# One signal per round of the expert loop, maxima by single heads, and the bias half by half

**Trace summary.** One profiled execution on the slowest core, in us unless ns is written; L12 is line 12 of the kernel. 1 busy time (PEld: TensorE's weight loads), 2 busy tenths in 40 slices (PEclk: granted clock), 3 DMA queues, 4 the chain that ended last, 5 costly groups with the idle time before them and its releaser, 6 DMA issues.

```text
span 686.5 us, 9329 instructions
## 1 busy us (share of the span) xinstructions
PE 499.0 (73%) x3008; PEld 264.5 (39%) x3008; DVE 473.9 (69%) x1257; ACT 318.9 (46%) x619; POOL 173.2 (25%) x206
## 2 busy tenths in 40 slices
PE   6768889999999989974729818459867585585340
PEld 2442322222222224443528716345453254585330
DVE  5987899898889746684827822849878265686242
ACT  2446567777777768632127614252520021574320
POOL 6251110000010000064440350450001527106235
PEclk9789999999999999995959956878989779699575
DMA  5015100366310300044137312010000123433222
GB/s 181 1 31 164 28 1 6 96 197 203 88 43 1 63 2 1 1 153 121 56 111 232 103 44 88 23 39 1 1 2 8 43 62 115 139 104 81 69 84 80
DMA packets 55510, 49.21 MB, mean 72 GB/s; under 512 B 5112, under 2 KB 47656, under 8 KB 55080
## 3 DMA queue, kind: packets, MB, share of 16 engines
q1 hardware_dynamic: 34840, 31.06, 15.1%
q0 software_dynamic: 4240, 9.45, 5.1%
q10 hardware_dynamic: 16384, 8.13, 4.0%
HBM read 25.85 MB, written 20.59 MB: 68 GB/s over the span
## 4 chain that ended last, share of the span: by engine, by line
PE 35%; DVE 24%; another core or an unknown queue 14%; ACT 10%; issue 8%; POOL 4%; DMA 2%; ACTq 1%; SPq 1%; POOLq 0%; DVEq 0%
DVE arena L895 8%; PE ps L842 7%; PE ps L832 6%; ACT arena L1397 5%; PE ps L786 3%; PE ps L1297 3%; POOL arena L1218 2%; ACT arena L1406 2%; PE ps L1273 2%; PE ps L1681 2%; POOL small L249 1%; DVE stat L257 1%; PE ps L202 1%; DVE arena L1945 1%
## 5 line engine op out<-in xcount | busy, mean ns | idle before, releaser
L965 ACT ACTIVATE arena<-ps 128x512 f32<-128x512 f32 x256 | 138.9, 601 | 52.2 <-PE ps L832 49.8
L895 DVE TENSOR_REDUCE arena<-ps 128x2 f32<-128x1024 f32 x112 | 131.9, 1219 | 14.8 <-PE ps L786 14.1
L1218 POOL DMA_INDIRECT arena<-rows_out,route x64 | 60.9, 952 | 127.9 <-DMA rows_out<-arena 108.5
L832 PE MATMUL ps<-arena 99*128 99x512 bf16 (+1 forms) x256 | 87.3, 390 | 2.6 <-ACT arena L965 1.1
L1202 POOL DMA_INDIRECT rows_in<-xl,route x64 | 62.6, 978 | 61.4 <-DVE route L1158 43.3
L842 PE MATMUL ps<-arena 128*32 128x512 f32 x512 | 68.9, 610 | 1.9 <-ACT arena L961 1.3
L1273 PE MATMUL ps<-w,arena 128*128 x248 | 37.6, 297 | 40.8 <-ACT arena L1387 35.2
L1446 DVE BATCH_NORM_STATS2 arena<-ps 128x6 f32<-128x128 f32 x124 | 27.1, 282 | 57.9 <-remote 35.0
L1297 PE MATMUL ps<-w,arena 128*128 x248 | 41.9, 323 | 23.8 <-ACT arena L1406 22.0
L249 POOL TENSOR_TENSOR small<-small,nhalf 128x8 f32<-128x8 f32 x11 | 18.2, 1659 | 137.4 <-DVE small L271 137.4
L1397 ACT ACTIVATE arena<-ps,route 128x128 f32<-128x128 f32 x124 | 46.5, 460 | 9.5 <-remote 7.2
(11 more groups left out here) (283 smaller groups left out, 846.6 us busy)
## 6 DMA issues: line engine op xcount, KB each, us to landing
arena<-rows_in SPq DMA_DIRECT2D x28, 256.0 KB, 3.7
rows_out<-arena ACTq DMA_DIRECT2D x28, 256.0 KB, 2.2
rows_in<-zerob SPq DMA_DIRECT2D x2, 1920.0 KB, 7.2
arena<-att_parts SPq DMA_DIRECT2D x40, 64.0 KB, 2.4
arena<-att_parts SPq DMA_DIRECT2D x18, 128.0 KB, 2.6
arena<-in_consts SPq DMA_DIRECT2D x2, 1024.0 KB
arena<-zerob SPq DMA_DIRECT2D x1, 2048.0 KB, 10.8
att_parts<-arena SPq DMA_DIRECT2D x6, 256.0 KB
```

The source lines that it names most:

```text
L832: pe.matmul(ps[:, score_bank(n), :], a_ks[rows, b, h0 + h4, i * P:(i + 1) * P], a_qs[rows, b, h0 + h4, half * 512:(half + 1) * 512], start ...
L895: nc.vector.tensor_reduce(negmax_of(o, keys)[:, h:h + 2, j], ps[:, bank:bank + 2, :], AX.X, ALU.max, negate=True).then_inc(a.mpu, 1)
L965: nc.scalar.activation(a_p[:, n % 16, :], ps[:, score_bank(n), :], ACT.Exp, scale=0.25).then_inc(a.ex, 1)
L1218: pool.indirect_dma_start(out=t_yg[:, b, k, j, :], out_offset=None, in_=rows_out[b], in_offset=bass.IndirectOffsetOnAxis(ap=r_slot[b][:, k ...
```

**Timings so far.**

- median of 3 runs: 689.07 us (688.93 to 692.99)
- the profiled execution: 688.3 us, span 686.5 us
- busy share of the span: TensorE 73%, VectorE 69%, ScalarE 46%, GpSimd 25%
- chain that ended last, by engine: TensorE 35%, VectorE 24%, another core or an unknown queue 14%, ScalarE 10%, issue 8%
- chain, by line: L895 (reduce of maxima) 8%, L842 (values) 7%, L832 (scores) 6%, L1397 (Gelu) 5%, L786 (maxima) 3%
- L786 in the span: 224 products, 43.7 us busy, mean 386 ns
- window 122 to 250 us: TensorE busy 120.76, VectorE 109.66, ScalarE 93.26 us; granted clock 1.00
- window 362 to 400 us (expert loop): TensorE busy 30.17, VectorE 29.14, ScalarE 25.15 us; granted clock 0.95

**Task.**

```python
x = x + 0.5 * ffn(layernorm(x))             # f0
x = x + attention(layernorm(x))             # 8 heads of 16, softmax(q k / 4) v, 1024 keys
x = x + 0.5 * ffn(layernorm(x))             # f2
x = x + 0.5 * experts(layernorm(x))         # m3
x = x + linear_attention(layernorm(x))
x = x + 0.5 * experts(layernorm(x))         # m5

def experts(x):                             # 16 experts, the 2 best of each row
    probs = softmax(x @ Wr + br)
    w, idx = top_k(probs, 2); w = w / w.sum(-1)
    h = gelu(layernorm(x @ W1 + b1) * g1 + be1)
    return sum_of_two(w * (h @ W2 + b2)[idx])
```

**Change tried.** Maxima: both halves of the keys for one head in one ring place, with 96 contraction rows (all six part products), not half of the keys for two heads on two groups of 64 rows (four part products); the join by a minimum goes. All heads use rows 0 to 98; the rows of ones are written by two DMAs, not by GpSimd. Expert loop: TensorE signals once, behind the last product of a round, and every reader waits for a count of rounds; rows are turned and copied one group further ahead, and ScalarE's order becomes Gelu, output copy, row copy, store. The second bias is signalled and added per half of x, and on GpSimd the root for the next layer norm stands behind six gathers of the second batch, not two.

```diff
-                        if o == 0:
-                            h, j, rows = h0 + k // 4, 4 * half + k % 4, MAIN[k // 4 % 2]
-                            for keys in range(2):
-                                ins = pe.matmul(ps[:, bank + keys, :], a_qs[rows, b, h, j * P:(j + 1) * P],
-                                                a_ks[rows, b, h, keys * 512:(keys + 1) * 512], start=True, stop=True)
-                        else:
-                            h, j, keys = max_pair(k)
-                            j += 4 * half
-                            for odd in range(2):
-                                ins = pe.matmul(ps[:, bank + odd, :], a_qs[MAIN[odd], b, h0 + h + odd, j * P:(j + 1) * P],
-                                                a_ks[MAIN[odd], b, h0 + h + odd, keys * 512:(keys + 1) * 512], start=True, stop=True)
+                        h, j = h0 + k // 4, 4 * half + k % 4
+                        for keys in range(2):
+                            ins = pe.matmul(ps[:, bank + keys, :], a_qs[0:96, b, h, j * P:(j + 1) * P],
+                                            a_ks[0:96, b, h, keys * 512:(keys + 1) * 512], start=True, stop=True)
                         ins.then_inc(a.mp, 1)
...
-                            if k == 15:
-                                dve.wait_ge(a.mpu, u + 1)
-                                nc.vector.tensor_tensor(negmax_of(o), negmax_of(o), negmax_of(o, 1), ALU.min).then_inc(a.joined, 1)
...
         def att_scalar_select(act, i):
             act.wait_ge(a.sp, i + 1)
-            if h % 2:
-                nc.scalar.activation(dst[64:128], ps[64:128, bank, :], ACT.Copy)
-                nc.scalar.activation(dst[0:32], ps[0:32, bank, :], ACT.Copy).then_inc(a.sel, 1)
-            else:
-                nc.scalar.activation(dst[0:96], ps[0:96, bank, :], ACT.Copy).then_inc(a.sel, 1)
+            nc.scalar.activation(select_of(i)[4], ps[0:96, SELECT_BANKS[i % 2], :], ACT.Copy).then_inc(a.sel, 1)
...
             for u in range(u0, last - LEAD):
                 hidden(u + LEAD)
-                if u + LEAD + 1 < last and u + LEAD + 1 != u0 + NGR:
-                    turn_in(u + LEAD + 1)
-                turn(u)
+                if u + LEAD + 2 < last:
+                    turn_in(u + LEAD + 2)
+                ins = turn(u)
                 if u == u0:
                     counts_read(pair[1])
                 else:
-                    out(u - 1)
-                if u + LEAD + 1 == u0 + NGR:
-                    turn_in(u + LEAD + 1)
+                    ins = out(u - 1)
+                ins.then_inc(t.made, 1)
...
             def gelu(u):
                 m, g = pair[(u - u0) // NGR], (u - u0) % NGR
-                act.wait_ge(t.zt, u + 1)
-                if u >= u0 + 2:
-                    act.wait_ge(t.y, u - 1)
+                act.wait_ge(t.made, turned(u))
...
             for u in range(u0, last - LEAD):
-                if u >= u0 + 2:
-                    store(u - 2)
-                if u + LEAD + 1 < last and u + LEAD + 1 != u0 + NGR:
-                    rows(u + LEAD + 1)
                 gelu(u)
                 if u > u0:
                     out_in(u - 1)
-                if u + LEAD + 1 == u0 + NGR:
-                    rows(u + LEAD + 1)
+                if u + LEAD + 2 < last:
+                    rows(u + LEAD + 2)
+                if u > u0 and u < last - 4:
+                    store(u - 1)
...
+        def b2_bank(b, q):
+            return HIDDEN_BANKS[2 * (1 - b) + q]
+
+        def moe_vector_b2_add(dve, vs, m):
+            dve.wait_ge(Moe.gb, m.i + 1)
+            for q in range(2):
+                xq = x[:, TB * m.b + 4 * q:TB * m.b + 4 * q + 4, :]
+                ins = nc.vector.tensor_tensor(xq, xq, ps[:, b2_bank(m.b, q), :].rearrange("p (a b) -> p a b", a=4), ALU.add)
             vs.step(ins)
...
-            moe_pool_fetch(pool, m3[1], {2: lambda: norm_pool_root(pool, n4, 0)})
+            moe_pool_fetch(pool, m3[1], {6: lambda: norm_pool_root(pool, n4, 0)})
...
             def behind_m3():
                 moe_vector_b2(dve, vs, m3)
+                moe_vector_b2_add(dve, vs, m3[0])
                 moe_vector_add(dve, vs, m3[0])
-                vs.finish(Chain(norm_vector_stats(dve, vs, n4, 0, False, False)))
+                norms = Chain(norm_vector_stats(dve, vs, n4, 0, False, False))
+                for _ in range(VARIANCE_DONE):
+                    vs.advance(norms)
+                moe_vector_b2_add(dve, vs, m3[1])
+                vs.finish(norms)
```

More of the change, by code:

```diff
@@ L481, in build @@
         a_tmp = arena_f(29696, 2, 4, P // 2)
-        a_nm = arena_f(30720, 2, 2, 16)
+        a_nm = arena_f(30720, 2, 16)
         a_nmr = arena_f(30784, NQ, 4)
@@ L493, in build @@
             stack = [sem(f"a_stack{i}") for i in range(4)]
-            onesv, joined = sem("a_ones_set"), sem("a_negmax_joined")
+            onesv = sem("a_ones_set")
             mp, mpu = sem("a_ring_filled"), sem("a_ring_taken")
@@ L514, in octet @@
             return b, h0, o % 2
[L516 to L523, removed]
+        STACKED = {1: 4 + 1, 2: 8, 4: 8 + 1, 6: 8}
         PAIRS = (4, 6)
@@ L595, in att_tensor_v @@
                 ins.then_inc(a.vps, 1)
-        Q_PARTS, K_PARTS = (0, 1, 0, 1, 0, 2), (1, 0, 0, 1, 2, 0)
+        Q_PARTS, K_PARTS = (0, 0, 1, 2, 0, 1), (1, 2, 0, 0, 0, 1)
         NSEL = 3 * NQ
@@ L604, in select_of @@
             if what == 0:
-                return h, 0, Q_PARTS, 0, a_qs[:, 0, h, 0:512]
-            return h, 3, K_PARTS, 512 * (what - 1), a_ks[:, 0, h, 512 * (what - 1):512 * what]
+                return h, 0, Q_PARTS, 0, a_qs[0:96, 0, h, 0:512]
+            return h, 3, K_PARTS, 512 * (what - 1), a_ks[0:96, 0, h, 512 * (what - 1):512 * what]
         def att_tensor_select(pe, i):
@@ L619, in att_tensor_select @@
                 one, two = parts[2 * c], parts[2 * c + 1]
-                at_row = PAIR_ROWS[h % 2][c]
-                out = ps[at_row:at_row + 32, SELECT_BANKS[i % 2], :]
+                out = ps[32 * c:32 * c + 32, SELECT_BANKS[i % 2], :]
                 if one == two:
@@ L630, in att_scalar_select @@
             act.wait_ge(a.sp, i + 1)
-            h, dst, bank = select_of(i)[0], select_of(i)[4], SELECT_BANKS[i % 2]
-            if h % 2:
-                nc.scalar.activation(dst[64:128], ps[64:128, bank, :], ACT.Copy)
-                nc.scalar.activation(dst[0:32], ps[0:32, bank, :], ACT.Copy).then_inc(a.sel, 1)
-            else:
-                nc.scalar.activation(dst[0:96], ps[0:96, bank, :], ACT.Copy).then_inc(a.sel, 1)
+            nc.scalar.activation(select_of(i)[4], ps[0:96, SELECT_BANKS[i % 2], :], ACT.Copy).then_inc(a.sel, 1)
         def two_banks(v):
@@ L692, in att_sync_back @@
         def att_sync_back(sp, b, i, quad, first=0):
+            hs = slice(NQ * quad, NQ * quad + NQ)
             sp.wait_ge(a.stored[2 * b + i], 48)
-            dst = (a_qs, a_ks)[i]
-            for odd in range(2):
[L697 to L702, removed]
+            dst, runs = ((a_qs, ((0, 1), (0, 1), (1, 2), (0, 2))), (a_ks, ((1, 2), (0, 1), (0, 1), (0, 2))))[i]
+            at = 0
+            for part, n in runs:
+                sp.dma_start(dst[at:at + DK * n, b, hs, first:],
+                             scratch[b, i, hs, part:part + n].rearrange("h k d s -> (k d) h s")[:, :, first:])\
+                    .then_inc(a.stack[2 * b + quad], 16)
+                at += DK * n
         def att_sync_negmax_rows(sp, first, last):
@@ L708, in att_sync_negmax_rows @@
                 for k in range(NQ):
-                    sp.dma_start(a_qs[MAX_ROWS[k % 2], b, h0 + k, 512 * half:512 * (half + 1)].rearrange("i (j s) -> i j s", j=4),
+                    sp.dma_start(a_qs[96:99, b, h0 + k, 512 * half:512 * (half + 1)].rearrange("i (j s) -> i j s", j=4),
                                  a_nmt[12 * k:12 * k + 12, o % 2, :]).then_inc(a.nmrow[o % 2], 16)
@@ L724, in att_tensor_row @@
             for j in range(4):
-                ins = pe.matmul(ps[MAX_ROWS[h % 2], ROW_BANKS[h], j * P:(j + 1) * P], negmax_parts(0)[:, h, :, j], identb[:, :],
-                                start=True, stop=True)
+                ins = pe.matmul(ps[96:99, ROW_BANKS[h], j * P:(j + 1) * P], negmax_parts(0)[:, h, :, j], identb[:, :], start=True, stop=True)
             ins.then_inc(a.rowp, 1)
@@ L730, in att_scalar_row, with negmax_of @@
             act.wait_ge(a.rowp, h + 1)
[L731 to L738, removed]
+            nc.scalar.activation(a_qs[96:99, 0, h, 0:512], ps[96:99, ROW_BANKS[h], :], ACT.Copy).then_inc(a.rowc, 1)
+        def negmax_of(o):
+            return a_nm[:, o % 2, :].rearrange("p (h j) -> p h j", h=NQ)
         def att_vector_negmax(dve, vs):
@@ L798, in ring_units @@
                             for j in range(4):
-                                ins = pe.matmul(ps[MAX_ROWS[h], bank + h, j * P:(j + 1) * P], negmax_parts(1)[:, 2 * k + h, :, j],
```

(106 more changed lines are left out.)

**After the run.** Faster: a run takes 1.1% less time than it did.

The changed kernel takes 682.33 us (median of 13 runs, 679.7 to 685.02), the kernel before 689.07 us (median of 13 runs on the same chip): ratio 0.9889, 95% interval 0.9862 to 0.9916, so 5.8 to 9.5 us faster. A few executions in the slower state of the chip (with the root alone one took 719.66 us) stand in the medians but not in the ratios and their intervals. The profiled execution took 680.11 us, its span is 678.0 us. The prediction was 706 us.

The account below looks back on a forecast made before the run. The prediction took TensorE to set the pace in attention and ScalarE, issuing without a gap, in the expert loop. Terms +18 - 2 + 8 - 7 = +17 us gave 706 us, range 691 to 717 us.

Parts of the forecast that it names:

- Single heads take away the overlap: 0.22 us for each of 112 pairs: Attention's maxima products on TensorE: lost overlap costs 24.6 us, some 7 us hidden by VectorE and slack, about +18 us.
- The predicted 2 us from single copies in the first octet: Attention, first octet: one copy instead of two for odd heads may return 2 us.
- The expert loop, +8 us: Both expert-loop runs: with one signal Gelu waits for the output product, 3.5 us a round, +4 us each run.
- The bias and the root, -7 us: Between the expert-loop runs: root behind four more gathers, bias by halves; the chain's 6.74 us wait with GpSimd, -7 us expected.
- The way to a time that is not slower: Expert loop: ScalarE's stalls during indirect transfers shrink with fewer waits, returning 10 us each run, ending at 686 us.

Follow-up runs that it names:

- The attention part alone: Kernel before with only single-head maxima on 96 rows, all heads on rows 0 to 98, ones by DMA: 690.84 us, ratio 0.9973.

**Why the prediction was wrong.**

The kernel became 7.6 us faster (0.9889), where 17 us slower was forecast. The main cause of the gain is the pair of edits behind the first expert stage: the second bias is added by halves, and on GpSimd the root for the next layer norm moves from behind two gathers to behind six. These alone gave 0.9895 (0.9858 to 0.9932), 7.3 us. The attention part alone gave 0.9973, the expert loop alone 1.0009; as differences the three make -8.5 us, the whole -7.6 us. Set against the forecast: attention +16 us (18 less 2) forecast and -1.9 us measured, the loop +8 and +0.6, bias and root -7 and -7.3.

- **The step that failed: "Single heads take away the overlap: 0.22 us for each of 112 pairs", +18 us.** Before, the two products of a pair for the row maxima ran side by side on two groups of 64 rows; with one head at a time on 96 rows they follow each other, and the forecast charged TensorE for that. The attention part alone came out 1.9 us faster. The 0.22 us was the difference of two lengths in the timeline, 0.39 us for an overlapped pair and 0.61 us for two products in a row. What a product costs on a busy TensorE is the distance to the next start. That was 0.32 us for the pair and 0.54 us for two scores ahead of it, together 0.86 us; with single heads it is 0.44 + 0.44 = 0.88 us. Overlap won 0.22 us, and going from full-row to half-row products and back cost 0.10 us each way. With the single-head products cut to 64 rows, which brings the changes back without any overlap, the kernel took 702.2 us against 690.84 us with 96 rows, and starts stood 0.54 us apart. The Trainium skill, TensorEngine Tiling (Array Packing), section Key Properties, says that changing the tiling mode drains TensorE; the trace agrees as far as that each change costs time, 0.10 us. Some loss stayed, 3.3 us over the last six of the eight parts of attention; by the starts it lies where maxima stand next to value products, which bring a change of form in either kernel (0.32 us before, 0.52 us after).
- **A gain that was not in the sum: no memsets on GpSimd.** With the rows of ones written by DMA, GpSimd's memsets go. The memsets for a half of x (two of 32 rows, two of 3 rows) had held up VectorE's normalisation, once per half. The timeline of the kernel before and of the changed one, VectorE's first such instruction after 14 us:

```profile
14.56 2.00 DVE L285 TENSOR_SCALAR xl<-x,small 128x128 f32<-128x128 f32 x1
14.68 1.80 POOL L997 MEMSET arena<- 32x2048 f32 x1
```

```profile
14.72 0.34 DVE L285 TENSOR_SCALAR xl<-x,small 128x128 f32<-128x128 f32 x1
```

  2.00 us for 0.34 us of work, ended 0.08 us behind the memset; in the other half two such instructions took 1.89 us before (at 46.01 us) and 0.60 us after (at 44.26 us). With the attention part alone the first instruction takes 0.34 us as well. No run took out the memsets alone, so their share of the gain is read from the traces. When the last part of the keys is made, the changed kernel is 3.0 us ahead (47.36 against 50.40 us). The predicted 2 us from single copies in the first octet were at most 0.8 us of the 3.8 us by which the maxima behind the first octet (one of the eight parts of attention) begin sooner (76.36 against 80.17 us). The Trainium skill, SBUF — State Buffer, section Who interferes with whom, has VectorE, in its two-port modes, and GpSimd share a port pair that the one issuing first keeps for its whole instruction while the other is blocked. The trace agrees that the wait is in full; but by the records the VectorE instruction, which was held, started first (14.56 against 14.68 us), so the order does not show here.
- **The expert loop, +8 us: the rounds were right, the end of the stage was not.** The forecast let one signal a round hold Gelu back until the output product is done, 3.5 us a round and not 3.08, and charged every such round in full. Rounds grew to 3.40 us. From the first Gelu to the first gather that costs 2.4 us in the first run of the loop (30.4 to 32.8) and 3.8 us in the second (29.55 to 33.34); in the first run 1.9 us of it is back at once, since the first Gelu comes 22.9 us behind the first scatter and not 24.8. Between the first gathers of the two batches it wins 3.1 and 2.0 us (39.85 to 36.79, 38.87 to 36.87). ScalarE's last stop during GpSimd's gathers ends at 410.47 us before and 410.20 us after. What is left then counts: before, an output copy still had to go ahead of Gelu, and the last store was issued at 424.93 us; after, Gelu goes on at once and the last store is at 421.41 us. In that tail, behind 10 us in which TensorE stood idle in either kernel, it was granted 0.56 of its full clock before (411 to 425 us), so mostly the lower of its two levels (1.2 and 2.4 GHz), and 0.79 after (411 to 422 us): some groups of eight products took 1.13 us and not 2.04 us. The clock is not the loop's doing alone: in four other runs with the loop as before it was 0.52 to 0.75 in the same stretch. In five such runs the first gathers lay 37.5 to 40.0 us apart in the first run of the loop and 38.3 to 39.0 us in the second, in the two kernels with the new loop 36.8 to 37.1 us. So the new loop is shorter there each time, but how much of the 3.1 us is the clock is not shown. With the loop alone the kernel came out between 0.9 us faster and 2.1 us slower.
- **The bias and the root, -7 us: right, in size and mechanism.** Both edits together measured -7.3 us. The wait is VectorE's, in front of the value product of the linear attention that follows. The halves let VectorE reach its statistics 2.9 us sooner. The root, no longer holding up gathers while it waits for these, lets the last gather start 5 us sooner (456.77 to 451.72 us with the root alone), and the wait of 6.8 us that ends behind the last gather falls to 0.7 us. By itself the root gave 3.2 us (0.9954), the halves 0.9 us (0.9987, not told from nothing). These add up to less than 7.3 us, but the intervals allow it, and in the traces the two add: from the bias products the value product comes 5.5 us sooner with the root, 3.0 us with the halves and 8.4 us with both.
- **The way to a time that is not slower was forecast through ScalarE's stalls, and that did not happen.** They did not shrink with fewer waits: in the gathers of the first run the longest is 10.4 us before and 10.1 us after, and the 15.3 us during the scatters came apart into 7.2, 4.3 and 5.0 us.

**What to carry to other kernels.**

Cost a product on a busy TensorE by the distance of its start from the next start, with its neighbours in place; here an overlap of half-row products did not pay as single pairs between full-row ones. Whether it pays where many stand together was not run. An instruction on an in-order queue that waits for another engine, as the root between gathers, costs all that stands behind it: put work that is ready ahead of it. Where a burst freezes the other engines, look at what is left when it ends, not at the pace before it.

**What was not expected of the hardware.**

- A change between 64-row and 99-row products costs TensorE 0.10 us in this trace (starts 0.54 us apart, not 0.44), nearly half of the 0.22 us from one full-row product of 512 columns to the next.
- A memset of 32 partitions on GpSimd (1.80 us) held a VectorE instruction of 0.34 us for 2.00 us.
- Late in most series of GpSimd's indirect transfers VectorE, ScalarE and TensorE stand still, here for 6 to 14 us, and often go on 3 to 4 us after its last one starts (456.77 and 460.15 us; 406.69 and 410.47 us); with the loop alone ScalarE went on 0.3 us ahead of the last one (405.88 and 406.15 us). The records name no releaser. That the wait of 6.8 us is tied to the gathers is shown by the root alone: the last gather moved up by 5 us, VectorE's own last step ahead of it hardly moved (453.11 and 453.64 us), and the wait fell to 0.7 us. What the engines lack in that time was not tried and stays open.
